# Tiles placed at 64-byte multiples, and the router's work redistributed, in a two-layer attention and expert kernel

## The chip, the core and the metric

One core of a Trainium2 chip. The metric is the device time of one execution in microseconds; smaller is better. Engines: TensorE (matmuls, "PE"), VectorE ("DVE"), ScalarE ("ACT"), GpSimd ("POOL"), and SyncE ("SP"), which issues most DMAs. Each runs its own instructions in order and waits on semaphores.

## What is computed

Four stages, each added to x, with x of shape (4, 1024, 256) in fp32:

```python
x = x + xattn0(layernorm(x), ctx_768)    # 8 heads of 64, 77 context rows
x = x + ffn0(layernorm(x))               # 2 of 8 experts for each batch
x = x + xattn1(layernorm(x), ctx_768)    # 16 heads of 64
x = x + ffn1(layernorm(x))               # 16 experts choose 64 rows each

# ffn0:
seq_rep = hidden_states.mean(axis=1)
probs = softmax(seq_rep @ gate_w)
top_w, top_i = top_k(probs, 2); top_w = top_w / top_w.sum()
out = sum of top_w[j] * (gelu(h @ w1[e] + b1[e]) @ w2[e] + b2[e]) over the two e = top_i[j]
```

## The kernel before

A tile is 128 rows of x; a batch has eight (NT = 8, TPC = 4 is half a batch). All of x stays in SBUF (x_res). Exact products are made from operands split into a high part rounded to fp32r and a low rest: hi x hi, lo x hi, hi x lo, three matmuls for one.

**Order.** Each engine's block of a phase is a hand-written loop over steps s, with lags (LAG_T, LAG_AV, LAG_RES and so on) that say how many steps later a part of unit u comes. A unit is one tile of queries for eight heads.

**First attention** (a0, 32 units, `attention_phase`). TensorE makes scores (L676), transposes the normalised exponentials (L686, L688) and multiplies by v (L698). DVE takes the maximum (L849) and subtracts it (L856), sums the exponentials (L861), adds the result to x (L874) and takes statistics (L878, L882). ACT does exp (L765) and copies the transposes out; POOL normalises (L987), forms the low part (L993) and adds a bias (L1000). "setup" turns the next batch's context into g and v during a pass of eight units (L511 to L523, L533 to L543). Raw statistics of batches 2 and 3 are taken in the first and second pass (L568, L572).

**Routing of batch 0** lies in the same loop. `router_sum` (L884) adds x * rstd over the eight tiles on DVE into the tile acc0, one per step from ROUTER_AT = 17 on. `route_pe` stage 0 sums over partitions, with a matmul by minus ones for the mean (mean_rstd); stages 1 and 2 and ACT's `route_act` turn that into logits. `route_dve` stage 0 subtracts the maximum; ACT takes exp; stage 1 forms probabilities, their top values and indices (route_i) and releases SP; stages 2 and 3 make the weights route_w and the table comb. SP then loads the chosen expert's weights into stage; ACT (`split_hi`, L241) and DVE (`split_lo`, L245) split them in eight pieces. Four tiles of batch 0 are turned ahead for the expert layer (EXTRA = TPC).

**Expert layer** (`ffn0_phase`). A batch has 32 steps: two experts, two halves of 512 rows, eight slices of the hidden width. A step is `hidden` (L1195: six matmuls of 512 columns), gelu on ACT (L1289), `split_hidden` on DVE (L1341, L1343) and, two steps later, `output` (L1212: twelve matmuls of 256 columns). Every eight steps `residual` (L1358) adds the result to x, after POOL's `add_bias` (L1418). `prep` (L1181, L1279, L1330) turns a tile. At the start POOL sums x * rstd of batches 1 to 3 (L1435 to L1442, 24 tiles), and only then adds biases; the routing of these batches (stages at ROUTE_AT = 13 and later) waits for the sums. From step 19 of batch 0 ACT and DVE split weights that were loaded after that routing.

The second attention (a1, 64 units) is the same code with two passes for each batch, without routing. The last stage computes with plain fp32 matmuls (L1618, L1630), a gather and a scatter by indirect DMA (L1796, L1804).

**Places of tiles.** `sb` (L148) allocates a tile behind the last one at a multiple of 32 bytes; nested contexts let tiles share a place.

```python
148	    def sb(self, name, shape, dt=F32, ctx=None):
149	        return (ctx or self.ctx).enter_context(self.nc.sbuf_tensor(name, shape, dt))
```

## Times and profile before

| what | us |
|---|---|
| median of 3 runs | 1093.64 |
| lowest, highest | 1090.84, 1096.4 |
| the profiled execution | 1093.16 |
| its span, first to last instruction | 1091.4 |

The profile is that of one execution. Busy times are of instructions; matmuls are pipelined, so what one costs is read from the distance between the starts of two, or from a run of them in the chain of waits. The granted clock is a share of full speed (2.4 GHz).

### The profile page before, as it was taken

Reading aid. Unit: us, or ns where it says so; the run is one execution under the profiler, and the core shown is the slowest. Engines: PE = TensorE matmul, PEld = TensorE weight load, DVE = VectorE, ACT = ScalarE, POOL = GpSimd, SP = SyncE. Lnnn points to the kernel's source line nnn. Section 1 sums busy time; section 2 is a strip of 40 time slices with the busy share of each in tenths; the row PEclk is TensorE's granted clock in tenths of the full one; section 3 lists DMA queues with packets and bytes.
Section 4 is the critical chain, followed back from the end, with each engine's and each line's share of the span. In section 5 each row is a group of like instructions: output and inputs, shape, how many; then the busy total and the mean of one; then the engine's idle time right before and its main releaser. Section 6 shows DMA issues by size and latency. Waiting matters only on the chain.

```text
span 1091.4 us, 19056 instructions
## 1 busy us (share of the span) xinstructions
PE 999.4 (92%) x7000; PEld 892.8 (82%) x7000; DVE 701.5 (64%) x1513; ACT 484.9 (44%) x1040; POOL 524.1 (48%) x571
## 2 busy tenths in 40 slices
PE   8899998699999999999999799999999997639983
PEld 5699888687899989999999699999999997328773
DVE  3688898885667576666744677877777776451111
ACT  4576555542433233343322555656656653313320
POOL 1577766596020010011000276776776776535875
PEclk9999999999999999999999899999999999859997
DMA  9000002020220220202100000000000001926873
GB/s 304 3 1 2 2 1 78 3 76 1 78 78 2 78 77 2 77 0 78 60 27 1 1 2 1 2 2 2 1 2 2 1 2 48 341 83 155 216 194 44
DMA packets 49123, 57.88 MB, mean 53 GB/s; under 512 B 5000, under 2 KB 45328, under 8 KB 49040
## 3 DMA queue, kind: packets, MB, share of 16 engines
q1 hardware_dynamic: 42896, 48.38, 13.7%
q0 software_dynamic: 6144, 8.39, 4.4%
q8 instruction: 52, 0.85, 0.3%
q14 instruction: 31, 0.25, 0.1%
HBM read 44.18 MB, written 12.58 MB: 52 GB/s over the span
## 4 chain that ended last, share of the span: by engine, by line
PE 61%; POOL 7%; DVE 4%; DMA 3%; issue 3%; ACT 1%; SPq 0%; DVEq 0%; POOLq 0%; ACTq 0%
PE banks L1212 15%; PE banks L1195 14%; PE banks L698 10%; PE banks L676 10%; PE banks L688 2%; POOL out L1804 2%; DMA out<-f1.yo,f1.rows 2%; PE banks L511 2%; PE banks L1618 2%; POOL f0.acc L1442 1%; POOL f0.scaled L1439 1%; PE banks L519 1%; POOL f1.xg L1796 1%; PE banks L686 1%; PE banks L1639 1%
## 5 line engine op out<-in xcount | busy, mean ns | idle before, releaser
L1289 ACT ACTIVATE f0.hid<-banks,f0.b 128x512 f32<-128x512 f32 x128 | 88.1, 688 | 241.4 <-PE banks L1195 233.8
L1212 PE MATMUL banks<-f0.w_hi,f0.h_hi 128*128 128x256 f32 x512 | 147.8, 289 | 1.5 <-DVE f0.h_lo L1343 1.5
L1212 PE MATMUL banks<-f0.w_lo,f0.h_hi 128*128 128x256 f32 x512 | 144.6, 282 | 0.0
L1212 PE MATMUL banks<-f0.w_hi,f0.h_lo 128*128 128x256 f32 x512 | 143.9, 281 | 0.0
L1341 DVE CAST f0.h_hi<-f0.hid 128x512 fp32r<-128x512 f32 x128 | 59.0, 461 | 121.7 <-ACT f0.hid L1289 121.3
L993 POOL TENSOR_TENSOR a1.pT_lo<-a1.pT,a1.pT_hi 128x640 fp32r<-128x640 f32 x64 | 100.3, 1567 | 67.6 <-ACT a1.pT L774 67.6
L130 POOL TENSOR_TENSOR wait_carry<-one 128x1 f32<-128x1 f32 x35 | 7.8, 223 | 252.0 <-DVE f0.xn L1324 136.7
L676 PE MATMUL banks<-g_hi,xT_hi 128*128 128x308 f32 x384 | 123.5, 322 | 1.3 <-DVE xT_lo L838 1.3
L676 PE MATMUL banks<-g_lo,xT_hi 128*128 128x308 f32 x384 | 117.7, 307 | 0.0
L676 PE MATMUL banks<-g_hi,xT_lo 128*128 128x308 f32 x384 | 117.7, 306 | 0.0
L1195 PE MATMUL banks<-xT_hi,f0.w_hi 128*128 128x512 f32 x256 | 102.3, 399 | 1.2 <-issue 1.2
L1212 PEld LDWEIGHTS banks<-f0.w_hi,f0.h_hi 128*128 128x128 f32 x512 | 96.5, 189 | 7.0 <-DVE f0.h_lo L1343 2.0
L987 POOL TENSOR_TENSOR a1.en<-a1.ex,a1.rc 128x512 f32<-128x512 f32 (+1 forms) x128 | 88.3, 711 | 28.3 <-DVE a1.rc L866 27.3
L1195 PE MATMUL banks<-xT_lo,f0.w_hi 128*128 128x512 f32 x256 | 101.8, 398 | 0.0
L1212 PEld LDWEIGHTS banks<-f0.w_hi,f0.h_lo 128*128 128x128 f32 x512 | 97.8, 191 | 4.5
L1195 PE MATMUL banks<-xT_hi,f0.w_lo 128*128 128x512 f32 x256 | 101.4, 396 | 0.0
L698 PE MATMUL banks<-v_hi,a1.pT_hi 128*128 128x256 f32 x320 | 95.6, 299 | 1.9 <-POOL a1.pT_lo L993 1.9
L1343 DVE TENSOR_TENSOR f0.h_lo<-f0.hid,f0.h_hi 128x512 fp32r<-128x512 f32 x128 | 93.6, 731 | 4.4
L1212 PEld LDWEIGHTS banks<-f0.w_lo,f0.h_hi 128*128 128x128 f32 x512 | 96.2, 188 | 0.0
L698 PE MATMUL banks<-v_lo,a1.pT_hi 128*128 128x256 f32 x320 | 90.3, 282 | 0.0
L698 PE MATMUL banks<-v_hi,a1.pT_lo 128*128 128x256 f32 x320 | 90.2, 282 | 0.0
L676 PEld LDWEIGHTS banks<-g_hi,xT_hi 128*128 128x128 f32 x384 | 73.4, 191 | 2.6 <-DVE xT_lo L838 1.8
(229 smaller groups left out, 2687.9 us busy)
## 6 DMA issues: line engine op xcount, KB each, us to landing
stage<-f_w SPq DMA_DIRECT2D x16, 1024.0 KB, 6.4
f1.w<-f_w SPq DMA_DIRECT2D x48, 256.0 KB, 4.1
x_res<-x_in SPq DMA_DIRECT2D x4, 1024.0 KB, 12.5
xn_rows<-f1.xn SPq DMA_DIRECT2D x4, 1024.0 KB, 5.6
out<-x_res SPq DMA_DIRECT2D x4, 1024.0 KB, 10.4
stage<-a_wqT SPq DMA_DIRECT2D x1, 1024.0 KB, 5.8
stage<-a_wo SPq DMA_DIRECT2D x1, 1024.0 KB, 8.4
w_next<-a_wk SPq DMA_DIRECT2D x1, 768.0 KB, 6.6
```

Source lines behind the costliest of these rows:

```text
L511: mm = pe.matmul(pr.bank[banks[odd]][:, bass.ts(r, NC)], wqT[rows, g * GP + r, bass.ts(j, P)], kT[rows, g * GP + r, bass.ts(b, NC)], start ...
L676: mm = pe.matmul(score_bank[u % 2][:, half, :], xt[:, kd, bass.ts(t, P)], gm[p][:, kd, bass.ts(half, HALF)], start=(i == 0), stop=(i == 3 ...
L688: mm = pe.transpose(probT_bank[:, bass.ts(c, P)], now[:, bass.ts(c, P)], pr.ident[:])
L698: mm = pe.matmul(av_bank[:, 0:D], pt[:, u % 2, bass.ts(c, P)], vm[p][:, c, :], start=(i == 0), stop=(i == 3 * NCH - 1))
L987: ins = pool.tensor_tensor(part.rearrange("p (h j) -> p h j", j=width)[:, :, 0:hi - lo], e3[:, :, lo:hi], rc[:, u % 2, :].unsqueeze(2).to_ ...
L993: pool.tensor_tensor(pT_lo[:, u % 2, :], pT[:, u % 2, :], pT_hi[:, u % 2, :].bitcast(F32), ALU.subtract).then_inc(pT_lo_done, 1)
L1195: mm = pe.matmul(h_bank[i % 2][:], w1_of(wt, j, kd, f), xt[:, kd, bass.ts(c, CHK)], start=(n == 0), stop=(n == 3 * KD - 1))
L1212: mm = pe.matmul(y_of(i, t), ht[:, i % RING, bass.ts(t, P)], w2_of(wt, j, f), start=(f == 0 and n == 0 and t % 2 == 0), stop=(f == FT - 1 ...
L1289: act.activation(hid[:, i % 2, :], h_bank[i % 2][:], ACT.Gelu, bias=b1[:, j, f:f + 1]).then_inc(gelu_done, 1)
L1341: dve.tensor_copy(h_hi[:, i % RING, :], hid[:, i % 2, :]).then_inc(h_hi_done, 1)
L1343: dve.tensor_tensor(h_lo[:, i % RING, :], hid[:, i % 2, :], h_hi[:, i % RING, :].bitcast(F32), ALU.subtract).then_inc(h_lo_done, 1)
L1618: mm = pe.matmul(dst[:, bass.ts(m, GT)], weights(e, n, kd, m * P, m * P + P), act_in(n, e)[:, bass.ts(kd, GT)], start=(kd == 0), stop=(kd ...
```

## The change

1. `sb` adds 32 bytes behind a tile whose size is an odd multiple of 32 bytes, and all phases allocate through it.
2. acc0 and `router_sum` are gone. For batch 0, `route_pe` stage 0 multiplies each of the eight tiles of x by its column of rstd, accumulated in PSUM: eight matmuls of 256 columns in place of two.
3. `route_dve` takes the top values (best) and indices from the logits in stage 0 and releases SP there; the subtraction for exp is stage 1, the probabilities stage 2. In the first attention stage 0 comes at step 24, stage 1 at 32, ACT's exp at 33, stages 2 and 3 at 36. In the expert layer stages 0 and 1 both come at step 16.
4. ROUTE_AT goes from 25 to 23, SPLIT_AT from 29 to 28; DVE splits two pieces in each of steps 32 to 35 in place of one in each of steps 32 to 39.
5. Five tiles are turned ahead (TURNED0); the expert layer's step 0 has no prep, and its first `normalise` comes behind `split_hidden(0)`.

The core of the diff (the same substitution of `pr.sb` in the other phases, and the passing on of new arguments, are left out):

```diff
@@ -33,6 +34,7 @@
 TAILS = 32
+HALF_LINE = 8
@@ -46,6 +48,7 @@
 JOBS0 = TOPK0
+TURNED0 = TPC + 1
@@ -111,8 +114,6 @@
-        self.acc = self.sb("acc0", [P, 2, D])
-        self.acc_done = self.sem("acc0_done")
@@ -146,7 +147,12 @@
     def sb(self, name, shape, dt=F32, ctx=None):
-        return (ctx or self.ctx).enter_context(self.nc.sbuf_tensor(name, shape, dt))
+
+        ctx = ctx or self.ctx
+        tile = ctx.enter_context(self.nc.sbuf_tensor(name, shape, dt))
+        if -(-math.prod(shape[1:]) // HALF_LINE) % 2:
+            ctx.enter_context(self.nc.sbuf_tensor(f"{name}.rest", [P, HALF_LINE], F32))
+        return tile
@@ -178,7 +184,7 @@
         self.topi = sb("topi", [P, B, 8])
-        self.neg = sb("neg", [P, B])
+        self.best = sb("best", [P, B, 8])
@@ -207,10 +213,10 @@
         dve.sem_inc(self.y_read, READ_CR0)
-        dve.sem_inc(self.xn_ready, TPC)
-        dve.sem_inc(self.xT_written, TPC)
-        dve.sem_inc(self.xT_hi_done, TPC)
-        dve.sem_inc(self.xT_lo_done, TPC + 2)
+        dve.sem_inc(self.xn_ready, TURNED0)
+        dve.sem_inc(self.xT_written, TURNED0)
+        dve.sem_inc(self.xT_hi_done, TURNED0)
+        dve.sem_inc(self.xT_lo_done, TURNED0 + 2)
@@ -255,11 +261,12 @@
             for b in range(lo, hi):
-                for half in range(2):
-                    pe.matmul(half_of(b)[0:1, :], self.ones[:], sums(b, half), start=(half == 0), stop=False)
+                for k, (weight, rows) in enumerate(sums(b)):
+                    pe.matmul(half_of(b)[0:1, :], weight, rows, start=(k == 0), stop=False)
@@ -311,9 +318,16 @@
             dve.wait_ge(self.routed_copy, 3 * n + 3)
-            self.then(dve, dve.tensor_reduce(self.neg[:, part], self.lg[:, part, :], AX_X, ALU.max))
-            dve.tensor_tensor(ez[:, part, :], self.lg[:, part, :], each(self.neg), ALU.subtract).then_inc(self.exp_ready, 1)
+            for b in range(lo, hi):
+                ins = dve.max(self.best[:, b, :], self.lg[:, b, :])
+            self.then(dve, ins)
+            for b in range(lo, hi):
+                ins = dve.max_index(self.pr.route_i[:, b, :], self.best[:, b, :], self.lg[:, b, :])
+            ins.then_inc(self.routed, 1)
         if stage == 1:
+            dve.tensor_tensor(ez[:, part, :], self.lg[:, part, :], self.best[:, part, 0:1].to_broadcast([P, hi - lo, E0]),
+                              ALU.subtract).then_inc(self.exp_ready, 1)
+        if stage == 2:
@@ -321,11 +335,7 @@
             self.then(dve, ins)
-            for b in range(lo, hi):
-                ins = dve.max_index(self.pr.route_i[:, b, :], top[:, b, :], probs[:, b, :])
-            ins.then_inc(self.routed, 1)
             dve.wait_ge(self.routed, n + 1)
-        if stage == 2:
@@ -352,8 +362,8 @@
-    EXTRA = TPC if front else 0
-    ROUTER_AT, ROUTE_AT, SPLIT_AT = 2 * NT + 1, 3 * NT + 1, 3 * NT + 5
+    EXTRA = TURNED0 if front else 0
+    ROUTE_AT, SPLIT_AT = 3 * NT - 1, 3 * NT + 4
@@ -718,9 +728,10 @@
                 if stage == 0:
-                    pe.wait_ge(pr.acc_done, NT)
-                front.route_pe(pe, 0, stage, 0, 1, route_bank, lambda b, half: pr.acc[:, half, :], lambda b: pr.row0[:],
-                               lambda b: pr.meanT0[:], pr.bank[MISC[0]])
+                    pe.wait_ge(rstd_done, 1)
+                    pe.wait_ge(res_done, NT)
+                front.route_pe(pe, 0, stage, 0, 1, route_bank, lambda b: [(pr.rstd[:, t:t + 1], pr.x[:, t, :]) for t in range(NT)],
+                               lambda b: pr.row0[:], lambda b: pr.meanT0[:], pr.bank[MISC[0]])
@@ -804,29 +815,31 @@
-            for s in range(UNITS + LAG_T):
+            for s in range(max(UNITS + LAG_T, len(uses))):
...
                     misc(*uses[s][0]["prep"])
+                if prep_due(s + AHEAD + 2):
+                    normalise(act, s + AHEAD + 2)
                 if s < UNITS:
-                    if prep_due(s + AHEAD + 2):
-                        normalise(act, s + AHEAD + 2)
...
                         misc(*uses[s][0]["setup"])
-                if s >= LAG_T:
+                if LAG_T <= s < UNITS + LAG_T:
...
                     exp(s)
-                if front and s - ROUTE_AT in (0, 1):
-                    route(2 * (s - ROUTE_AT) + 1)
+                if front and s == ROUTE_AT:
+                    route(1)
+                if front and s == UNITS + 1:
+                    route(3)
...
             if front:
-                for piece in range(UNITS + LAG_T - SPLIT_AT, PIECES0):
+                for piece in range(len(uses) - SPLIT_AT, PIECES0):
@@ -880,17 +893,6 @@
-
-            def router_sum(t):
-                if t == 0:
-                    dve.wait_ge(rstd_done, 1)
-                to, xt, r = pr.acc[:, t % 2, :], pr.x[:, t, :], pr.rstd[:, t:t + 1]
-                if t < 2:
-                    dve.tensor_scalar(to, xt, r, None, ALU.mult).then_inc(pr.acc_done, 1)
-                else:
-                    dve.wait_ge(pr.acc_done, t - 1)
-                    dve.scalar_tensor_tensor(out=to, in0=xt, scalar=r, in1=to, op0=ALU.mult,
-                                             op1=ALU.add).then_inc(pr.acc_done, 1)
@@ -946,27 +948,23 @@
                     exp_rec(s - 1)
-                if front and s == ROUTE_AT + 2:
-                    front.route_dve(dve, 0, 1, 0, 1)
...
                     score_sub(s)
-                if front and 0 <= s - ROUTER_AT < NT:
-                    router_sum(s - ROUTER_AT)
-                if front and s == ROUTER_AT:
+                if front and s == ROUTE_AT - 2:
+                    dve.wait_ge(rstd_done, 1)
...
                     front.route_dve(dve, 0, 0, 0, 1)
-                if front and s == ROUTE_AT + 3:
-                    dve.wait_ge(front.const_in, 48)
-                    for stage in (2, 3):
-                        front.route_dve(dve, 0, stage, 0, 1)
-                if front and UNITS <= s < UNITS + PIECES0:
-                    split_lo(s - UNITS)
+                if front and s == UNITS:
+                    front.route_dve(dve, 0, 1, 0, 1)
+                if front and UNITS <= s < UNITS + PIECES0 // 2:
+                    for piece in (0, 1):
+                        split_lo(2 * (s - UNITS) + piece)
@@ -975,6 +973,10 @@
                         take_mean(dve, b)
+                if front and s == UNITS + LAG_RES:
+                    dve.wait_ge(front.const_in, 48)
+                    for stage in (2, 3):
+                        front.route_dve(dve, 0, stage, 0, 1)
@@ -1134,10 +1136,10 @@
-        def preps_of_step(i, last):
+        def preps_of_step(i, first, last):
...
             if i < TPC:
-                return [TPC + i]
+                return [] if first and TPC + i < TURNED0 else [TPC + i]
@@ -1379,23 +1381,25 @@
-            normalise(0, TPC)
...
                         if first:
+                            if i == 0:
+                                normalise(0, TURNED0)
...
                                     combT_copy(n)
-                            stage = i - ROUTE_AT - 3
-                            if 0 <= stage < 4:
-                                fr.route_dve(dve, 1, stage, 1, B)
-                        for t in preps_of_step(i, last):
+                            if i == ROUTE_AT + 3:
+                                for stage in (0, 1):
+                                    fr.route_dve(dve, 1, stage, 1, B)
+                            if i - ROUTE_AT - 4 in (0, 1):
+                                fr.route_dve(dve, 1, i - ROUTE_AT - 2, 1, B)
+                        for t in preps_of_step(i, first, last):
```

## Rows read from the trace of the kernel before

**Rows 1.** The page, part 1: busy us (share of the span) x instructions.

```profile
PE 999.4 (92%) x7000; PEld 892.8 (82%) x7000; DVE 701.5 (64%) x1513; ACT 484.9 (44%) x1040; POOL 524.1 (48%) x571
```

**Rows 2.** Busy time by stretch: from:to, length, each engine, granted clock, DMA share, GB/s.

```profile
120.00:160.00 40.00, 36.11 (x275) 32.93 (x274) 35.59 (x73) 22.30 (x52) 27.54 (x30) 0.96 0.00 1
...
297.00:600.00 303.00, 303.00 (x1953) 274.19 (x1953) 190.19 (x419) 102.13 (x175) 30.88 (x54) 1.00 0.13 43
600.00:906.00 306.00, 299.97 (x2460) 280.78 (x2459) 229.59 (x451) 177.91 (x413) 206.43 (x220) 0.98 0.01 1
...
187.00:191.00 4.00, 3.94 (x20) 3.97 (x21) 3.44 (x8) 1.28 (x3) 2.73 (x3) 0.58 0.01 3
```

**Rows 3.** The chain of waits in the first expert layer: start us, us, what.

```profile
312.01 1.43 PE banks L1212 x12
313.44 1.39 PE banks L1195 x6
```

**Rows 4.** The same chain in the second attention, and in the last stage.

```profile
640.16 1.70 PE banks L676 x12
...
704.72 1.79 PE banks L698 x15
...
979.80 3.46 PE banks L1618 x16
```

**Rows 5.** TensorE in order of time: start us, us, engine, line, operation.

```profile
187.41 0.42 PE L698 MATMUL banks<-v_hi,a0.pT_lo 128*128 128x256 f32 x1
...
188.48 0.41 PE L698 MATMUL banks<-v_hi,a0.pT_hi 128*128 128x256 f32 x1
```

**Rows 6.** VectorE in order of time, line L856, which marks a unit.

```profile
37.44 0.79 DVE L856 TENSOR_TENSOR a0.ex<-banks,a0.mx 128x616 f32<-128x616 f32 x1
...
75.37 0.79 DVE L856 TENSOR_TENSOR a0.ex<-banks,a0.mx 128x616 f32<-128x616 f32 x1
...
115.05 0.79 DVE L856 TENSOR_TENSOR a0.ex<-banks,a0.mx 128x616 f32<-128x616 f32 x1
...
160.71 0.80 DVE L856 TENSOR_TENSOR a0.ex<-banks,a0.mx 128x616 f32<-128x616 f32 x1
...
197.98 0.80 DVE L856 TENSOR_TENSOR a0.ex<-banks,a0.mx 128x616 f32<-128x616 f32 x1
```

**Rows 7.** Groups by line, forms kept apart: busy us, mean ns of one.

```profile
L892 DVE SCALAR_TENSOR_TENSOR acc<-x_res,rstd,acc 128x256 f32<-128x256 f32 x6 | 9.0, 1504 | 0.0
```

**Rows 8.** VectorE in order of time, routing of the first batch, and a split.

```profile
172.50 0.16 DVE L314 TENSOR_REDUCE f0.neg<-f0.logits 128x1 f32<-128x8 f32 x1 [0.84 <-ACT f0.logits L294]
172.69 1.37 DVE L315 TENSOR_TENSOR f0.ez<-f0.logits,f0.neg 128x8 f32<-128x8 f32 x1
...
182.48 0.80 DVE L856 TENSOR_TENSOR a0.ex<-banks,a0.mx 128x616 f32<-128x616 f32 x1
...
183.27 1.52 DVE L330 TENSOR_TENSOR f0.pair<-f0.top 128x1 f32<-128x1 f32 x1
...
214.62 0.66 DVE L245 TENSOR_TENSOR f0.w_lo<-stage,f0.w_hi 128x512 fp32r<-128x512 f32 x1
```

**Rows 9.** POOL in order of time, at the hand-over.

```profile
216.54 1.73 POOL L1005 TENSOR_TENSOR rstd<-a0.ve,a0.power 128x8 f32<-128x8 f32 x1 [7.63 <-DVE a0.ve L902]
...
218.41 0.61 POOL L1435 TENSOR_TENSOR f0.acc<-x_res,rstd 128x256 f32<-128x256 f32 x1
```

**Rows 10.** VectorE in order of time, first residual of the expert layer.

```profile
256.40 0.48 DVE L1358 SCALAR_TENSOR_TENSOR x_res<-banks,route_w,x_res 128x256 f32<-128x256 f32 x1 [4.99 <-POOL x_res L1418]
```

**Rows 11.** The chain of waits from 270 to 298 us.

```profile
275.09 0.19 DVE f0.ez L315
...
281.14 5.13 DMA stage<-f_w
...
292.45 2.56 PE banks L1212 x12
```

**Rows 12.** TensorE in order of time at the bias matmuls.

```profile
290.89 0.48 PE L1237 MATMUL banks<-f0.b,f0.combT 8*128 8x256 f32 x1 [0.60 <-DVE f0.combT L1379]
```

More of the change, by code:

```diff
@@ L10 @@
+import math
 from contextlib import ExitStack
@@ L1061, in sb @@
         def sb(nm, shape, dt=F32):
-            return ctx.enter_context(nc.sbuf_tensor(f"f0.{nm}", shape, dt))
+            return pr.sb(f"f0.{nm}", shape, dt, ctx)
         def sem(nm):
@@ L1221, in route @@
                     pe.wait_ge(pool_acc_done, (B - 1) * NT)
-                fr.route_pe(pe, 1, stage, 1, B, lambda b: half_of(1, b), lambda b, half: acc[:, b - 1, half, :],
+                fr.route_pe(pe, 1, stage, 1, B, lambda b: half_of(1, b), lambda b: [(fr.ones[:], acc[:, b - 1, half, :]) for half in range(2)],
                             lambda b: row[:, place(b), :], lambda b: meanT[:, place(b), :, :], t_bank[0])
@@ L1310, in body @@
                             route(i - ROUTE_AT)
-                    for t in preps_of_step(i, last):
+                    for t in preps_of_step(i, first, last):
                         prep(b, t)
```

6 lines of the change are left out of this document (3 added, 3 removed).

## The prediction

> **What bounds the kernel now.** I read the page's busy shares first, then the busy times by stage, then single rows of each stage. The page says TensorE 92% of the span and VectorE 64% [rows 1]. The windows say where that is so: from 297 to 600 us (first expert layer) TensorE is busy for all 303.00 us, from 600 to 906 us (second attention) for 299.97 of 306, and between 120 and 160 us (first attention) it is 36.11 of 40, with VectorE at 35.59 [rows 2]. So from 297 to 906 us only what a matmul itself costs counts. In the first attention VectorE shares the bound. Between the two lies a hand-over (212 to 297 us) in which single waits decide.
>
> **Tiles at multiples of 64 bytes.** Tiles lie one after another in steps of 32 bytes. Adding up the sizes in the order of declaration, x_res to ident end on a multiple of 64, route_w takes 32 bytes, and from there on nearly all large tiles start 32 bytes past one: stage, w_hi, w_lo, g, v, xT, a1.pT and the like. Only x_res, hid, h_hi, h_lo, ex and a few more start on one. After the change all do.
>
> For the other engines I expect nothing. ex has three slots of 2464 bytes, so slot 1 starts 32 bytes off and slots 0 and 2 do not: the subtraction of step 24 (slot 0) and those of steps 28 and 31 (slot 1) take 0.80 us alike [rows 6, 8]. The DMAs I set at nothing too, since one row of stage or f1.w is over 1 KB long; no row here tests it.
>
> TensorE is the question. Twelve matmuls of 256 columns take 1.43 us and six of 512 take 1.39 us [rows 3], twelve of 308 take 1.70 us and fifteen of 256 take 1.79 us [rows 4]: 119.2, 231.7, 141.7 and 119.3 ns each. The streamed operands (w, xT, v) all start 32 bytes off a multiple of 64, so 256 columns (1024 bytes) touch 17 lines of 64 bytes and 512 touch 33. g's four slices start at 32, 0, 48 and 16 bytes off and touch 20 lines each, before and after alike. Per line touched this gives 7.01, 7.02, 7.08 and 7.02 ns: close to proportional. The rival reading, a fixed cost and a rate, goes through 256 and 512 columns with 0.44 ns per column and 6.7 ns, and gives 142.1 for 308; the line reading gives 140.4; measured 141.7. This doesn't settle it. What speaks for lines: at granted clock 0.58 on average, so mostly at 1.2 GHz, 256 columns take (188.48 - 187.41) / 5 = 214 ns [rows 5], which is 256 / 1.2 GHz and nothing more, and the plain fp32 matmuls of the last stage, on tiles just as misplaced, take 3.46 / 16 = 216 ns for 256 columns [rows 4]. So the extra shows only where operands are asked for fastest, as it would if reading them were the limit. The stationary side doesn't matter by these rows: L1212 has h on a multiple, L698 has pT off it, and both take 119 ns.
>
> If a line costs 7.02 ns, each matmul of 256 or 512 columns saves one. A step of the expert layer has 18 of them: 0.126 us. Of its 128 steps I count the 115 from step 13 of the first batch on (before that POOL sets the pace, below): 14.5 us. The second attention has 64 units x 15 = 960: 6.7 us. The first attention's I leave at 0.2 us. **Sum 21.4 us; the other end is 0.** I take 21.4.
>
> The Trainium skill speaks against this edit: its page "SBUF — State Buffer", section Specifications, has cachelines of 16 bytes with a penalty for each crossing. A shift by 32 bytes crosses as many of these, and the sum would hold 0 for this part; that is the second case below. The page "TensorE: Matmul & The Clock Gate", section Back-to-back issue gap, has N / 2.4 + 2.5 ns, so 109 and 216 ns; by it more than one line would be left to win.
>
> **First attention.** The subtraction L856 marks a unit. First pass 37.44 to 75.37, second 115.05 - 75.37 = 39.7, third 160.71 - 115.05 = 45.7, last seven units 197.98 - 160.71 = 37.3 us [rows 6]. The third pass carries the router's eight sums on VectorE; six of them take 1504 ns on average [rows 7]. It has no statistics of a raw batch, which the first and second passes have. Without the sums I take the first pass's 37.9, plus 0.9 for the copies of mean (step 17), 0.6 for the mean_rstd pair, and for routing at step 23, 2.0: some 0.7 for the waits, as now two units later, and six more fp32 matmuls of 216 ns [rows 4] = 1.3 us. That is 41.4: **-4.3 us**. In the last seven units the routing now costs a wait of 0.84, a subtraction of 1.37, later 1.52 for a single sum of pairs [rows 8]; with the last of the eight sums at step 24 and the four small operations between, some units run long and the others take 3.9 to 4.6. After, step 24 has the wait, one maximum and one index (some 0.5 together), steps 25 to 30 nothing: 5.3 + 4 x 4.0 + 2 x 4.2 = 29.7: **-7.6 us**. Together -12 us; ends -7 (pass three as long as the second, and half of the second term) and -15.
>
> **Tail.** After the last residual VectorE had five weight splits of 0.66 us left [rows 8]; at two a step more of them fall into its earlier waits and two are left: -2.0. In their place stand eleven small probability operations at step 36 and the subtraction at step 32: 0.16 to 0.2 each with some 0.03 between when POOL is idle, up to 1.52 when it isn't [rows 8, 11]; I take 2.8 together. They are ahead of the last statistics, hence of POOL's rstd (216.54) and of its sums (218.41) [rows 9]. -2.0 + 2.8 = **+0.8 us**, ends -1 and +4 (several at over 1 us). The fifth turned tile lets TensorE run its second hidden product without waiting, but the first residual waits 4.99 us for POOL's bias [rows 10], which is queued behind POOL's sums of batches 1 to 3; so what TensorE gains before 256 us is lost there: 0. The same holds for the experts' weights that arrive some 15 us earlier, and for the next load, which follows the splits: both covered.
>
> **Routing of batches 1 to 3.** The index now comes in step 16 and not 17: where the ez subtraction stood (275.09) come three maxima and three indices, about 0.9 us. So the load that started at 281.14 starts near 277, over 4 us earlier [rows 11]. But TensorE didn't wait for it. What is won is what came of it: ACT's late gelu, the late combT copy, and TensorE's one wait of 0.60 us at 290.89 [rows 12]. After that wait the clock fell: the twelve matmuls took 2.56 instead of 1.43 us [rows 3, 11]. 0.60 + 1.13 = **-1.7**, ends 0 and -2.3 (the six matmuls behind them were slow too). exp now starts 0.8 us later in step 16, beside running matmuls: 0.
>
> **Sum.** The profiled execution took 1093.16 us (span 1091.4), as good as the median of 1093.64. 1093.2 - 21.4 - 12 + 0.8 - 1.7 = **1059**.
>
> **The rivals.**
> 1. Alignment does nothing (the extra is a fixed cost and a rate; the edit moves tiles and no time): 1093.2 - 12 + 0.8 - 1.7 = 1080. For it: the 308 columns lie 0.4 ns from that line and 1.3 from mine. This is also the case in which the change doesn't do what it says.
> 2. Aligned tiles take the whole extra away: 256 columns cost half of the 216 ns that fp32 takes for them, 108, and 512 cost 216: 12 x 11 + 6 x 16 = 0.23 us a step, 26 us for 115, and 960 x 11 = 10.6 us: 37 instead of 21.4, 1044. Against it: one line explains only 7 of the 11 and 16 ns. This is near the skill page's gap named above.
> 3. Slower: with both operands of L1212, L698 and L1195 at the same offset, the two reads of a matmul could collide on lines where they now alternate, and each matmul gains 7 ns instead of losing them. Of 18 x 115 + 960 = 3030 matmuls that is +21 us: 1093.2 - 12.9 + 21 = 1101. It decides from 12.9 / 3030 = 4.3 ns a matmul on. Against it: L698 has both off by 32 and is no slower than L1212, which doesn't.
> 4. The first attention stays as it is, since TensorE's first router stage (nine matmuls ahead of ACT's exp) costs what the eight sums cost: with lines 1071, without 1092.
>
> **How the numbers follow.** Forecast (lines and attention) 0.55; rival 1 0.28; rival 2 0.05; rival 3 0.04; rival 4 0.08, a third of it without lines. The forecast's own ends: 1055 to 1068. For 8 in 10 the range must take in rival 1 with its ends (1076 to 1085): **1053 to 1084**. A measurement of this kernel tells some 0.5% (5.5 us) from no change: faster 0.93, within 0.03, slower 0.04.
>
> **What would show it.** Lines: L1195's six in 1.35 us and L1212's twelve in 1.35, L676's twelve unchanged at 1.70; if all stay, rival 1. Attention: step 16 to step 24 in 41 us and seven units in 30. Tail: from the last subtraction to POOL's first sum 21 us. Routing: the load issued 4 us after gelu of step 16, no wait of TensorE at the bias matmuls. What would make it wrong is above all a price per line that isn't there, and next small operations of VectorE that stay slow in step 36.

## The result and the profile after

The changed kernel takes 1077.82 us (median of 4 runs, 1076.55 to 1079.81) beside 1093.13 before: a ratio of 0.9859, 95% interval 0.983 to 0.9889. That is 15.3 us less; 34 were forecast. Measured a second time (after_again) it took 1080.22 beside 1093.41, ratio 0.9871 (0.9852 to 0.9891). Its page, part 1, and the busy times by stretch, which answer to [rows 1, 2]:

```profile
PE 989.1 (92%) x7012; PEld 885.7 (82%) x7012; DVE 687.0 (64%) x1506; ACT 484.6 (45%) x1041; POOL 523.9 (49%) x571
```

```profile
120.00:160.00 40.00, 39.99 (x313) 34.80 (x312) 30.61 (x68) 23.64 (x56) 28.90 (x33) 1.00 0.01 1
297.00:600.00 303.00, 300.27 (x1973) 270.87 (x1971) 190.89 (x419) 103.02 (x178) 30.31 (x53) 0.99 0.13 43
600.00:906.00 306.00, 300.14 (x2474) 283.00 (x2471) 230.47 (x459) 177.87 (x417) 214.65 (x226) 0.99 0.01 1
```

From 120 to 160 us TensorE is now busy for 39.99 of 40 us (36.11 before) and VectorE for 30.61 (35.59); in the profile of the second measurement TensorE is busy for 38.46. The stretch to 600 us now takes in the start of the second attention. The chain of waits, beside [rows 3, 4]:

```profile
291.01 1.39 PE banks L1197 x6
...
292.62 1.42 PE banks L1214 x12
...
614.13 1.77 PE banks L708 x15
616.12 1.70 PE banks L686 x12
```

Six of 512 columns are where they were (1.39), twelve of 308 too (1.70); twelve of 256 went from 1.43 to 1.42 and fifteen from 1.79 to 1.77. VectorE's subtraction, which marks a unit (steps 0, 16, 24 and 31), and GpSimd's first sum, beside [rows 6, 9]:

```profile
37.04 0.79 DVE L869 TENSOR_TENSOR a0.ex<-banks,a0.mx 128x616 f32<-128x616 f32 x1
...
115.98 0.79 DVE L869 TENSOR_TENSOR a0.ex<-banks,a0.mx 128x616 f32<-128x616 f32 x1
...
158.62 0.80 DVE L869 TENSOR_TENSOR a0.ex<-banks,a0.mx 128x616 f32<-128x616 f32 x1
...
189.59 0.80 DVE L869 TENSOR_TENSOR a0.ex<-banks,a0.mx 128x616 f32<-128x616 f32 x1
```

```profile
210.71 1.58 POOL L1439 TENSOR_TENSOR f0.acc<-x_res,rstd 128x256 f32<-128x256 f32 x2
```

Read against the same marks of before, and further on against the starts of VectorE's cast of the hidden tile (the cast of step 32 starts at 324.18 before and 313.55 after), the 15.5 us between the two spans (1091.4, 1075.8) fall like this:

| stretch | before | after | difference | forecast |
|---|---|---|---|---|
| start to step 16 | 115.05 | 115.98 | +0.9 | 0 |
| step 16 to 24 (third pass) | 45.66 | 42.64 | -3.0 | -4.3 |
| step 24 to 31 (seven units) | 37.27 | 30.97 | -6.3 | -7.6 |
| step 31 to GpSimd's first sum (tail) | 20.43 | 21.12 | +0.7 | +0.8 |
| to the cast of expert step 24 (routing of 1 to 3) | 82.17 | 79.43 | -2.7 | -1.7, and lines |
| cast of step 24 to that of step 127 | 296.43 | 293.83 | -2.6 | -13 (103 x 0.126) |
| to the last subtraction of the second attention | 313.95 | 312.15 | -1.8 | -6.7 |
| to the end | 180.41 | 179.73 | -0.7 | 0 |

The +0.9 is the clock. Where its first fall comes only behind step 16, this stretch takes 114.75 (e8_early_probs) to 115.20 us (h3_before_moved), and 115.43 to 117.92 in the profiles with a fall ahead of it. From 36 to 70 us it was granted in full before and 0.95 after (one fall of 3.4 us, from 46.1); before had its own fall of 3.4 us at 125.5, in the third pass. Length, engines and clock of before, then of after:

```profile
36.00:70.00 34.00, 29.61 (x237) 27.02 (x238) 27.73 (x59) 20.98 (x49) 21.41 (x25) 1.00 0.01 2
```

```profile
36.00:70.00 34.00, 29.83 (x229) 27.31 (x229) 27.00 (x58) 19.67 (x45) 20.36 (x24) 0.95 0.01 2
```

### The profile page after: what moved, and what is told of

It reads as the page before. It is cut to its first block, busy times and chain, and to the rows that moved or that the text cites. A ratio compares the mean times of both kernels' runs of the same rounds, so it can differ in the third digit from the quotient of the medians.

```text
span 1075.8 us, 19076 instructions
## 1 busy us (share of the span) xinstructions
PE 989.1 (92%) x7012; PEld 885.7 (82%) x7012; DVE 687.0 (64%) x1506; ACT 484.6 (45%) x1041; POOL 523.9 (49%) x571
## 3 DMA queue, kind: packets, MB, share of 16 engines
q1 hardware_dynamic: 42896, 48.38, 13.9%
## 4 chain that ended last, share of the span: by engine, by line
PE 65%; POOL 6%; DVE 3%; DMA 3%; issue 2%; ACT 1%; DVEq 0%; SPq 0%; POOLq 0%
PE banks L1214 15%; PE banks L1197 15%; PE banks L708 10%; PE banks L686 10%; PE banks L1622 3%; PE banks L698 2%; DMA f1.xg<-xn_rows,f1.rows 2%; PE banks L521 2%; POOL f0.acc L1446 1%; PE banks L529 1%; POOL f0.scaled L1443 1%; PE banks L1634 1%; POOL out L1808 1%; PE banks L696 1%; PE banks L1643 1%
## 5 line engine op out<-in xcount | busy, mean ns | idle before, releaser
L1214 PE MATMUL banks<-f0.w_hi,f0.h_hi 128*128 128x256 f32 x512 | 146.7, 287 | 1.6 <-DVE f0.h_lo L1345 1.6
L1214 PE MATMUL banks<-f0.w_lo,f0.h_hi 128*128 128x256 f32 x512 | 144.0, 281 | 0.0
L1214 PE MATMUL banks<-f0.w_hi,f0.h_lo 128*128 128x256 f32 x512 | 143.8, 281 | 0.0
L686 PE MATMUL banks<-g_lo,xT_hi 128*128 128x308 f32 x384 | 118.2, 308 | 0.0
L1214 PEld LDWEIGHTS banks<-f0.w_hi,f0.h_hi 128*128 128x128 f32 x512 | 96.5, 188 | 7.1 <-DVE f0.h_lo L1345 2.1
L1214 PEld LDWEIGHTS banks<-f0.w_hi,f0.h_lo 128*128 128x128 f32 x512 | 97.6, 191 | 3.5
L708 PE MATMUL banks<-v_hi,a1.pT_hi 128*128 128x256 f32 x320 | 95.0, 297 | 2.0 <-POOL a1.pT_lo L995 2.0
L1214 PEld LDWEIGHTS banks<-f0.w_lo,f0.h_hi 128*128 128x128 f32 x512 | 96.2, 188 | 0.0
L708 PE MATMUL banks<-v_lo,a1.pT_hi 128*128 128x256 f32 x320 | 89.5, 280 | 0.0
L708 PE MATMUL banks<-v_hi,a1.pT_lo 128*128 128x256 f32 x320 | 89.4, 279 | 0.0
```

What stands on the lines that cost most here:

```text
L686: mm = pe.matmul(score_bank[u % 2][:, half, :], xt[:, kd, bass.ts(t, P)], gm[p][:, kd, bass.ts(half, HALF)], start=(i == 0), stop=(i == 3 ...
L708: mm = pe.matmul(av_bank[:, 0:D], pt[:, u % 2, bass.ts(c, P)], vm[p][:, c, :], start=(i == 0), stop=(i == 3 * NCH - 1))
L1214: mm = pe.matmul(y_of(i, t), ht[:, i % RING, bass.ts(t, P)], w2_of(wt, j, f), start=(f == 0 and n == 0 and t % 2 == 0), stop=(f == FT - 1 ...
```

## Experiments on the tiles' places

**Undo the alignment alone** (e1_off), and **do it alone** in the kernel before (e2_aligned):

```diff
-        tile = ctx.enter_context(self.nc.sbuf_tensor(name, shape, dt))
-        if -(-math.prod(shape[1:]) // HALF_LINE) % 2:
-            ctx.enter_context(self.nc.sbuf_tensor(f"{name}.rest", [P, HALF_LINE], F32))
-        return tile
+        return ctx.enter_context(self.nc.sbuf_tensor(name, shape, dt))
```

> The changed kernel with its tiles where the allocator puts them (steps of 32 bytes), all else as changed. Theory from the two traces: a matmul of 256 columns gains 2 ns where its tiles start on a multiple of 64 bytes and those of 308 and 512 gain nothing, so 12 x 2 ns in each of some 115 steps (2.8 us), 960 x 2 ns in the second attention (1.9 us) and 480 x 2 ns in the first (1.0 us) come back: 1077.8 + 5.7 = 1083.5. The forecast's theory, 7 ns per line of 64 bytes: 1077.8 + 21.4 = 1099. Rival, alignment does nothing: 1078.

> The kernel before with aligned tiles and nothing else. Theory of 2 ns per matmul of 256 columns: 1093.1 - 5.7 = 1087.4. The forecast's 7 ns per line: 1072. Alignment does nothing: 1093. If this run gains much more than the run without alignment loses, the parts of the change are not additive.

Measured: 1081.33 us without alignment (ratio to before 0.9897, 0.9879 to 0.9914), which is 3.5 and 1.1 us above the two medians of the changed kernel, and 1092.41 for the aligned kernel before (0.9995, 0.9981 to 1.0008). The price of 7 ns per line is refuted: 1099 and 1072 would have been its times. But the two runs don't agree with a plain 2 ns either: the aligned kernel before gained nothing that can be measured. What differed between the two aligned kernels was where the later tiles lie: the router's tile neg (32 bytes) had become best (128 bytes), and so h started 64 bytes past a multiple of 128 in the kernel before with alignment and on it in the changed one.

So I worked out, for each kernel, where the streamed tile (w for the output matmul L1214, v for the attention's L708) and the stationary one (h, pT) start modulo 128 bytes, and moved them by padding alone:

```diff
+        self.sb("before_stage", [P, 2 * HALF_LINE])
         self.stage = self.sb("stage", [P, STAGE])
...
         self.comb = sb("comb", [P, B, E0])
+        sb("after_comb", [P, 2 * HALF_LINE])
```

g1_swap has only the first of the two (64 bytes; w, v, xT and all later tiles move), g2_both has both (h and pT move by another 64). h1, h2, h4 and h5 have them at 96 and 32, 64 and 96, 96 and 0, 64 and 32 bytes. Beside g1 and g2 the changed kernel ran once more as it is (after_again).

> The changed kernel as it is, beside the next three on the same chip. Expected 1077.8 like the first time, a matmul of the output stage (h with w, 256 columns) at 117.1 ns as in the two aligned runs of the first call that keep the change's last tiles (117.07 and 117.13), not at the 117.6 of its first profile, if the half nanosecond is a matter of the chip; the steps 32 to 96 of the expert layer then take 91.07 x 2 = 182.1 us.

> The changed kernel with 64 bytes of padding ahead of stage, so every later tile moves by 64 bytes and all stay on multiples of 64: the streamed w, v, xT go from 64 past a multiple of 128 to 0, the stationary h and pT from 0 to 64. In the runs so far the output matmul took 119.8, 119.2, 119.3 and 117.1 ns with (w, h) at (32, 64), (64, 64), (32, 32) and (64, 0) past a multiple of 128, the attention's 119.2, 118.2, 117.7 and 117.6 with (v, pT) at (32, 32), (64, 64), (32, 0) and (64, 0). Theory S, the stationary tile must start on a multiple of 128 bytes: both back to 119.2 and 118.2, while the scores (stationary xT) and the hidden matmuls (stationary w1), now on a multiple of 128, gain up to 2 ns from 141.5 and 232; per step 12 x 2 ns lost and 6 x 2 won: 1077.8 + 2.8 - 1.4 + 0.6 - 1.5 = 1078.5. Theory R, the two operands must not start on the same offset within 128 bytes: (0, 64) is as good as (64, 0), 117.1, and 1077.8 stays. Theory M, only the streamed one counts: below 117.1.

> The same with 64 more bytes after the router's last tile, so that w, v, xT and h, pT all start on multiples of 128. Theory S: output and attention matmuls at 117.1 and 117.6, and hidden and score matmuls up to 2 ns faster: 768 x 2 ns in the expert layer, 768 in the second attention and 384 in the first, 1077.8 - 3.8 = 1074. Theory R: offsets equal, so 119.2 and 118.2 again: 1077.8 + 3.5 = 1081. Theory M: as in the swapped run.

> The changed kernel with padding that puts w, v and xT 32 bytes past a multiple of 128 and leaves h and pT on one: (streamed, stationary) = (32, 0) for the output and the attention matmuls. So far (64, 0) and (0, 64) gave 117.1 to 117.6 ns in both and (32, 0) 117.7 in the attention; (0, 0), (64, 64), (32, 32) gave 118.2 to 119.9, and (32, 64) 119.8 in the output. Theory D, what counts is how far the stationary tile starts past the streamed one, modulo 128 bytes (64 and 96 good, 0 and 32 bad), and not the multiple of 64: output at 117.3, attention at 117.7, the whole as the changed kernel, 1079 (mean of its two medians, 1077.8 and 1080.2). Rival, output matmuls want both tiles on multiples of 64: output back at 119.3, 1082.

> The changed kernel with w, v and xT on multiples of 128 bytes and h and pT 32 past one: (0, 32). Theory D: a distance of 32 is bad as in the kernel before, output 119.5, attention 118.5 to 119.3, the whole 1079 + 3.5 to 5 = 1083. Rival, bad is only an equal offset, and the (32, 64) of the kernel before was slow of another cause: 117.3 and 117.6, 1079.

> The changed kernel at (streamed, stationary) = (32, 96) past a multiple of 128: distance 64, neither on a multiple of 64. Theory D: output 117.1, attention 117.6, as at the other distances of 64, and the whole 1078 to 1080. If w at 32 gave the hidden matmuls their 229.2 ns: 229 here too and 1077. If h on a multiple of 128 did: 232. Rival to D, the stationary tile on a multiple of 64: output 119.3, 1082.

> The changed kernel at (0, 96): distance 96, the streamed tile on a multiple of 128. Theory D: output 117.4, attention 116.7 to 117.7. If a distance of 96 is better than 64 also for the hidden matmuls: 229.2 ns and 1077. If h on a multiple of 128 gave those: 232 and 1079.

And in the kernel before, which keeps its streamed tiles 32 past a multiple of 128, only the stationary ones are moved (h3_before_moved):

```diff
+        sb("before_h", [P, 16])
         h_hi = sb("h_hi", [P, RING, CHK], F32R)
...
+        sb("before_pT_hi", [P, 24])
         pT_hi = sb("pT_hi", [P, 2, PW], F32R)
```

> The kernel before with 64 bytes of padding ahead of h_hi and 96 ahead of pT_hi, nothing else: h, pT_hi and pT_lo now start on multiples of 128 bytes, w, v, xT stay 32 past one; distances of 96 where they were 32 (output) and 0 (attention). Theory D: output matmul from 119.8 to 117.4 ns, attention from 119.2 to 117.7 or 116.7: 12 x 2.4 x 115 = 3.3 us and 1440 x 1.5 to 2.5 = 2.2 to 3.6 us; if the hidden matmuls fall from 232.7 to 229.2 as at (32, 0) in the changed kernel, 690 x 3.5 = 2.4 us more: 1093.1 - 5.5 to 9.3 = 1084 to 1088. Rival, the gain belongs to the changed kernel's schedule, since alignment alone gave the kernel before 1 us: 1092.

All of them in one table (in it "streamed" is the operand whose columns pass through the array, "stationary" the one that is loaded ahead). The matmul columns are means of the spacing from one start to the next within a group (some 1370 output, 1240 attention and 630 hidden matmuls in each trace; spacings over one and a half times the median, where the clock was half, are left out); "64 steps" is the time from the start of the cast of expert step 32 to that of step 96, and "55 units" that from subtraction 8 to subtraction 63 of the second attention. Offsets are (streamed, stationary); the distance is stationary minus streamed, modulo 128.

| kernel | output: offsets, distance | ns | 64 steps, us | attention: offsets, distance | ns | 55 units, us | hidden, ns | median, us |
|---|---|---|---|---|---|---|---|---|
| before | (32, 64) 32 | 119.8 | 184.37 | (32, 32) 0 | 119.2 | 257.77 | 232.7 | 1093.1 |
| e2_aligned | (64, 64) 0 | 119.2 | 183.83 | (64, 64) 0 | 118.2 | 256.72 | 232.7 | 1092.4 |
| h3_before_moved | (32, 0) 96 | 116.9 | 182.02 | (32, 0) 96 | 118.4 | 257.38 | 231.5 | 1089.9 |
| after | (64, 0) 64 | 117.6 | 182.77 | (64, 0) 64 | 117.6 | 256.56 | 232.1 | 1077.8, 1080.2 |
| e1_off | (32, 32) 0 | 119.3 | 184.04 | (32, 0) 96 | 117.7 | 256.60 | 232.2 | 1081.3 |
| g1_swap | (0, 64) 64 | 117.1 | 182.13 | (0, 64) 64 | 117.6 | 256.54 | 232.1 | 1077.9 |
| g2_both | (0, 0) 0 | 119.9 | 184.10 | (0, 0) 0 | 119.3 | 257.84 | 230.0 | 1087.2 |
| h1_off32 | (32, 0) 96 | 117.4 | 181.60 | (32, 0) 96 | 116.7 | 255.59 | 229.2 | 1077.0 |
| h2_stat32 | (0, 32) 32 | 119.8 | 184.37 | (0, 32) 32 | 118.2 | 256.93 | 231.9 | 1081.5 |
| h4_32_96 | (32, 96) 64 | 117.1 | 182.13 | (32, 96) 64 | 117.1 | 255.92 | 232.1 | 1077.1 |
| h5_0_96 | (0, 96) 96 | 117.5 | 181.60 | (0, 96) 96 | 116.8 | 255.65 | 229.2 | 1074.9 |

The output matmul sorts by distance without an exception: 116.9 to 117.6 ns at 64 and 96, 119.2 to 119.9 at 0 and 32. Whether a tile starts on a multiple of 64 says nothing: h1 and h4 stream from 32 past one and are among the fastest, g2 has all of these tiles on multiples of 128 and has the slowest matmuls. Between g1 and g2 only the stationary tiles and those behind them move, and the output matmul goes from 117.1 to 119.9 ns. The casts of steps 32 and 96 show it without averages. First h5_0_96, then g2_both:

```profile
312.82 0.43 DVE L1345 CAST f0.h_hi<-f0.hid 128x512 fp32r<-128x512 f32 x1 [1.73 <-ACT f0.hid L1293]
...
494.42 0.43 DVE L1345 CAST f0.h_hi<-f0.hid 128x512 fp32r<-128x512 f32 x1 [1.68 <-ACT f0.hid L1293]
```

```profile
316.13 0.43 DVE L1345 CAST f0.h_hi<-f0.hid 128x512 fp32r<-128x512 f32 x1 [1.76 <-ACT f0.hid L1293]
...
500.23 0.43 DVE L1345 CAST f0.h_hi<-f0.hid 128x512 fp32r<-128x512 f32 x1 [1.71 <-ACT f0.hid L1293]
```

181.60 against 184.10 us for the same 64 steps, by padding. The chain of waits of h5_0_96, then of g2_both, has it step by step, with six hidden matmuls between the groups of twelve:

```profile
449.61 1.37 PE banks L1199 x6
450.98 1.41 PE banks L1216 x12
```

```profile
450.57 1.44 PE banks L1216 x12
452.01 1.38 PE banks L1199 x6
```

In the kernel before, the same casts, as it is and then with the stationary tiles moved (h3_before_moved):

```profile
324.18 0.43 DVE L1341 CAST f0.h_hi<-f0.hid 128x512 fp32r<-128x512 f32 x1 [1.77 <-ACT f0.hid L1289]
...
508.55 0.43 DVE L1341 CAST f0.h_hi<-f0.hid 128x512 fp32r<-128x512 f32 x1 [1.72 <-ACT f0.hid L1289]
```

```profile
323.81 0.43 DVE L1343 CAST f0.h_hi<-f0.hid 128x512 fp32r<-128x512 f32 x1 [1.74 <-ACT f0.hid L1291]
...
505.84 0.43 DVE L1343 CAST f0.h_hi<-f0.hid 128x512 fp32r<-128x512 f32 x1 [1.68 <-ACT f0.hid L1291]
```

The move alone takes 184.37 - 182.02 = 2.35 us out of 64 steps and 3.4 out of the whole (1089.92, ratio 0.9964, 0.9951 to 0.9976). That is less than was expected (1084 to 1088) and more than its rival (1092): the output matmul did what was expected (116.9 ns), but the attention gained 0.8 ns and not 1.5 to 2.5, and the hidden matmuls 1.2 and not 3.5. The aligned kernel before had distances of 0 in both, so its output matmul stayed among the slow ones (119.2).

**Against what was expected.** after_again was to show 117.1 ns and 1077.8 us and showed 117.6 and 1080.2. For g1, g2, h1, h2, h4 and h5 the theory that held in the output matmul each time is that of the distance (R, then D). Their medians lie at what it gave or up to 2 us below, but for g2: 1087.2 in place of 1081. Its profiled execution took 1083.1, 5.4 more than the changed kernel's; its four slowest took 1086.7 to 1088.4 with less of the clock granted over the whole (0.962 to 0.964, against 0.969 in the profiled one), and of those there is no trace. So not all of 7 to 9 us is the price of the matmuls.

The Trainium skill's page "SBUF — State Buffer" (section "A bandwidth-pool intuition that's wrong (but worth ruling out)") has a second, independent read port for the loading of weights. Taken as no interaction at all between the two operands, that isn't what these runs show: the same matmuls differ by up to 2.8 ns (117.1 and 119.9) as the stationary tile moves against the streamed one.

**What stays open here.** Why the distance matters is not shown, and distances between the multiples of 32 weren't tried. The attention matmul doesn't sort by it: h3 at a distance of 96 takes 118.4 ns, e2_aligned at 0 and h2 at 32 take 118.2. Its offsets (32, 0) gave 117.7 (e1_off), 116.7 (h1) and 118.4 (h3); other tiles differ in place between them. Still, the six kernels at 117.7 ns or less have distances of 64 and 96, and the slowest two a distance of 0. The hidden matmuls' 229 to 230 ns in h1, h5 and g2 go neither with the distance, nor with w's place, nor with h on a multiple of 128 (after has it, at 232). And at identical addresses the changed kernel had 117.6 ns and 182.77 us both times, where four variants of it that differ in the routing or the turned tiles (e5, e6, e7 and e8, below) had 117.1 and 182.13. So something besides the places of tiles moves the output matmul by 0.5 ns.

## Experiments on the first attention

**VectorE's eight sums back** (e3_sums), with the routing at step 25 as before:

```diff
-    ROUTE_AT, SPLIT_AT = 3 * NT - 1, 3 * NT + 4
+    ROUTER_AT, ROUTE_AT, SPLIT_AT = 2 * NT + 1, 3 * NT + 1, 3 * NT + 5
...
-                    pe.wait_ge(rstd_done, 1)
-                    pe.wait_ge(res_done, NT)
-                front.route_pe(pe, 0, stage, 0, 1, route_bank, lambda b: [(pr.rstd[:, t:t + 1], pr.x[:, t, :]) for t in range(NT)],
+                    pe.wait_ge(pr.acc_done, NT)
+                front.route_pe(pe, 0, stage, 0, 1, route_bank, lambda b: [(front.ones[:], pr.acc[:, half, :]) for half in range(2)],
...
+                if front and 0 <= s - ROUTER_AT < NT:
+                    router_sum(s - ROUTER_AT)
```

> The changed kernel with the eight sums over the first batch's tokens back on VectorE (steps 17 to 24) and the routing back at step 25; index from logits, late probabilities, two splits a step and alignment stay. Theory A, the sums on VectorE are the cost: subtraction of step 16 to that of step 24 takes 45.5 us again (42.6 now), the seven units after it 34 (31.0 now), the whole 1077.8 + 6 = 1084. Rival B, the gain of the last seven units is all from the probabilities taken out of them: 45.5 and 31.5, the whole 1081. Rival C, TensorE's own sums cost as much as VectorE's: 1078.

Measured: 1081.49 us (0.9902, 0.9883 to 0.9921). Step 16 to 24 takes 44.07 us and the seven units 32.28; none of the three theories had both. The changed kernel's third pass takes 42.64 us in its first profile and 44.04 in its second (after_again), and the 1.4 between them lies in the unit of step 17, 5.80 and 7.32 us. One small VectorE operation in it takes 0.34 or 1.60 us; the first profile, then the second, then what GpSimd does in the second:

```profile
121.64 0.34 DVE L588 TENSOR_SCALAR a0.bare_ve<-a0.bare_mv 128x8 f32<-128x8 f32 x1
```

```profile
122.20 1.60 DVE L588 TENSOR_SCALAR a0.bare_ve<-a0.bare_mv 128x8 f32<-128x8 f32 x1
```

```profile
122.20 1.56 POOL L995 TENSOR_TENSOR a0.pT_lo<-a0.pT,a0.pT_hi 128x640 fp32r<-128x640 f32 x1
```

So in the third pass TensorE's sums save 1.4 us against VectorE's in one execution and nothing in the other; in the units behind it the run with VectorE's sums, whose routing comes two steps later, takes 1.3 us more than either profile (30.97, 30.88). The rest of before's 45.66 was the clock's fall at 125.5: e2_aligned and e3_sums, with the same VectorE work and no fall there, have 44.09 and 44.07. What TensorE's sums cost stands in the changed kernel's own trace, TensorE in order of time in step 23:

```profile
148.52 3.61 PE L269 MATMUL banks<-x_res,rstd 128*1 128x256 f32 x16
151.97 0.59 PE L270 MATMUL banks<-f0.minus_ones,f0.mean_rstd_sum 128*1 128x256 f32 x2
152.49 0.33 PE L696 MATMUL banks<-ident,a0.en 128*128 128x128 f32 x1
```

Nine plain fp32 matmuls leave 18 records and take 152.49 - 148.52 = 3.97 us, 0.44 each. The 216 ns of [rows 4] is a record, and a plain fp32 matmul of 256 columns has two. The Trainium skill counts four passes through the array for true fp32 ("FP8 and Floating Point Precision", TensorE Precision Notes), and 4 x 256 columns at 2.4 GHz are an estimated 427 ns; the trace agrees, with 441.

**The probabilities early again** (e8_early_probs): exp in step 24, the small operations in steps 25 and 26, as before; all else as changed.

```diff
                 if front and s == ROUTE_AT + 1:
                     front.route_dve(dve, 0, 0, 0, 1)
-                if front and s == UNITS:
                     front.route_dve(dve, 0, 1, 0, 1)
+                if front and s == ROUTE_AT + 3:
+                    dve.wait_ge(front.const_in, 48)
+                    front.route_dve(dve, 0, 3, 0, 1)
```

(stage 2 goes ahead of the maximum of step ROUTE_AT + 2, and ScalarE's exp follows the unit's in step 24.)

> The changed kernel with exp and the probabilities of the first batch early again: subtraction and exp at step 24, the small operations at steps 25 and 26; sums on TensorE, index from logits, two splits a step stay. Theory: the seven units after the subtraction of step 24, 31.0 us now, take 33 to 35, as VectorE waits for ScalarE's exp (the kernel before had one unit of 7.70 us there where the run with VectorE's sums has 4.76), and the tail (last subtraction to GpSimd's first sum, 21.1 us) loses 1.4 to 2.8: together +0.5 to +2.5, 1080 to 1081.5. Rival: the seven units stay at 31 and only the tail shortens: 1077.5.

Measured: 1082.80 us (0.9908, 0.9894 to 0.9922), slower than expected. The seven units take 37.34 us in place of 30.97 (33 to 35 were expected), and the tail 18.95 in place of 21.12. The expectation was that VectorE would wait for ScalarE's exp; it didn't, and was held up by its own small operations instead. VectorE in order of time, within the unit of step 24, then GpSimd, then TensorE:

```profile
162.83 1.07 DVE L334 TENSOR_TENSOR f0.probs<-f0.ez,f0.rtot 128x8 f32<-128x8 f32 x1
163.94 0.17 DVE L336 MAX8 f0.top<-f0.probs 128x8 f32<-128x8 f32 x1
164.14 1.61 DVE L339 CAST f0.topi<-route_i 128x8 f32<-128x8 uint32 x1
165.67 0.75 DVE L340 TENSOR_TENSOR f0.pair<-f0.top 128x1 f32<-128x1 f32 x1
```

```profile
162.82 1.39 POOL L987 TENSOR_TENSOR a0.en<-a0.ex,a0.rc 128x512 f32<-128x512 f32 x2
164.16 1.57 POOL L993 TENSOR_TENSOR a0.pT_lo<-a0.pT,a0.pT_hi 128x640 fp32r<-128x640 f32 x1
165.66 0.74 POOL L1000 TENSOR_TENSOR x_res<-x_res,a0.bo 128x256 f32<-128x256 f32 x1
```

```profile
168.58 0.30 PE L696 MATMUL banks<-ident,a0.en 128*128 128x128 f32 x1 [3.22 <-issue]
```

The cast of eight numbers takes 1.61 us, as long as GpSimd's operation beside it (164.16 to 165.73); in the changed kernel's tail the same cast takes 0.17. The unit takes 10.30 us (4.76 in the changed kernel), and TensorE idles for 3.22 us, up to 168.58; then its clock falls, at 169.8, for 3.4 us. Late probabilities are thus worth 6.4 us in the units, the clock's fall included, and cost 2.2 in the tail, where the same operations run at 0.16 to 0.17 (205.19 to 206.46 in the changed kernel):

```profile
205.19 0.16 DVE L332 TENSOR_REDUCE f0.tot<-f0.ez 128x1 f32<-128x8 f32 x1
...
206.46 0.16 DVE L342 TENSOR_TENSOR route_w<-f0.top,f0.rpair 128x2 f32<-128x2 f32 x1
```

**Sums as columns** (e7_columns), to make the 3.97 us cheaper: x stationary, one column streamed. The copy of the row of sums and the matmuls that spread it go with it.

```diff
+                for kd in range(KD):
+                    col = half_of(0)[:, kd:kd + 1]
+                    for t in range(NT):
+                        pe.matmul(col, self.pr.x[:, t, bass.ts(kd, P)], self.pr.rstd[:, t:t + 1], start=(t == 0), stop=False)
+                    mm = pe.matmul(col, self.minus[:, 0:P], self.mr_sum[:, 0:1], start=False, stop=True)
```

> The changed kernel with the first batch's sums taken as columns: the tile of x is the stationary operand, rstd (one column) the streamed one, 18 matmuls of one column in place of nine of 256; the row, its copy and the two matmuls that spread it go, ScalarE spreads the column while it copies. Theory: in the first attention's third pass TensorE sets the pace (unit of step 23: 8.32 us, in which the nine fp32 matmuls take 3.97 us, two records of 0.22 us each, and the spreading 0.7 us with a wait), so cheap matmuls there shorten the unit by 2.5 to 3.5 us: 1075. Rival: each of the 36 weight loads of fp32 costs as much as the 0.22 us it replaces (then 36 x 0.22 = 7.9 us, the unit 4 us longer, 1081). Second rival: VectorE is late by then, and the unit shortens by 1 us at most.

Measured: 1081.29 us (0.9885, 0.9868 to 0.9902), no gain; the unit of step 23 takes 10.55 us in place of 8.32. TensorE there:

```profile
151.66 1.84 PE L271 MATMUL banks<-rstd,x_res 128*128 128x1 f32 x16
153.37 0.36 PE L272 MATMUL banks<-f0.mean_rstd_sum,f0.minus_ones 128*128 128x1 f32 x2
153.59 3.19 PE L271 MATMUL banks<-rstd,x_res 128*128 128x1 f32 x16
156.64 0.56 PE L272 MATMUL banks<-f0.mean_rstd_sum,f0.minus_ones 128*128 128x1 f32 x2
```

A record with one streamed column still takes 1.84 / 16 = 0.115 us, half of the 0.22 of one with 256 columns, so at full clock 36 of them would cost 4 us, as much as the nine. Then the granted clock fell to 0.50 (154.0 to 160.8 us) and the second sixteen took 3.19. So the rival that expected no gain from the loads came, at half its price.

## Experiments on the rest

**The index of batches 1 to 3 late** (e5_late_index), from the probabilities, as before:

```diff
                             if i == ROUTE_AT + 3:
-                                for stage in (0, 1):
-                                    fr.route_dve(dve, 1, stage, 1, B)
+                                fr.route_dve(dve, 1, 1, 1, B)
```

(the maximum moves into stage 1, the three indices into stage 2.)

> The changed kernel with the experts of batches 1 to 3 chosen from the probabilities, as before; the first batch's from logits. Theory: the next weights start some 4 us later, TensorE waits 0.6 us for the bias matmuls and its clock falls behind that for 1.1 to 1.8 us: +1.7 to +2.4, so 1079.5 to 1080.2. Rival: the wait of 0.6 us was of another cause (the copy of the transposed weights behind VectorE's queue), and the time stays at 1078.

Measured: 1081.01 us (0.9888, 0.987 to 0.9907). The load starts at 275.15 us and not at 268.75, and TensorE waits again; then the changed kernel at the same matmuls:

```profile
284.66 1.56 PE L1246 MATMUL banks<-f0.b,f0.combT 8*128 8x256 f32 x6 [0.52 <-DVE f0.combT L1388]
```

```profile
282.07 1.56 PE L1239 MATMUL banks<-f0.b,f0.combT 8*128 8x256 f32 x6
```

From the cast of step 16 to that of step 24 it takes 24.91 us against 24.32 (and 26.76 before): the wait is back, 0.6 us, but the clock stays full behind it. The profiled executions differ by 3.4 us (1081.13, 1077.72), and only 0.6 of it belongs to the index; 1.5 us lie in the unit of step 17, before the edit has any effect (7.32 us, as in the second profile of the changed kernel above). The median, 1081.01, is 0.8 us above the changed kernel's second.

**Four turned tiles** (e6_four): `TURNED0 = TPC`.

> The changed kernel with four tiles turned ahead in the first attention in place of five. Forecast's theory: the first residual of the expert layer waits for GpSimd's bias in either, so nothing, 1079. Rival: TensorE's second hidden product has to wait for the fifth tile, and what it gains before is not lost at the residual: +0.5 to +1.5, 1080.

Measured: 1078.41 us (0.9871, 0.9856 to 0.9886): between the two medians of the changed kernel, as forecast; from the end of GpSimd's last sum to the cast of step 24 it takes 42.79 us against 42.50.

## Why the prediction was wrong

**Tiles at multiples of 64 bytes, -21.4: this is the step that failed.** "If a line costs 7.02 ns" had no line behind it. That four rows gave the same quotient was a coincidence of 17, 20 and 33 with a price per column that is almost constant (0.45 to 0.47 ns); the alternative in the prediction's own text, a fixed cost and a rate, described the same four numbers, and the 512-column row, which should have fallen to 1.35, stayed at 1.39. Both stretches in which lines were to count gained little: -2.6 us in the 103 steps from step 24, and -1.8 to the last subtraction of the second attention, of which the 55 units show 1.2 (the second profile has 313.53 us for that stretch, only 0.4 less than before). And not by the lines, but by where the change happened to put the stationary tiles. e1_off separates the two: taking the alignment away gives back 2.1 of the 2.6 us (295.91 against 293.83) as the distance of h and w falls from 64 to 0, and nothing in the second attention (55 units in 256.60 against 256.56), where pT had moved already because best is larger than neg. The alignment is thus worth 1 to 3.5 us of the whole, and not 21.4. The stated absence of an effect of the stationary side was the second error: it rested on L1212 and L698 both taking 119 ns, which were both bad places, distance 32 and 0.

**Rival 1 (1080) is the case that came**, though the edit does do something: e1_off, the change without alignment, took 1081.3. The stated range held 1077.8 only because it was widened for this rival; the forecast's own ends were 1055 to 1068. **Rival 2** fell with the lines. **Rival 3** named a real thing, that the two operands' places interact, but at the wrong period, since the change's offsets, equal modulo 64, are 64 apart modulo 128 and fast, and at the wrong size: g2_both has them equal modulo 128, and its output matmul takes 119.9 ns, no more than before's 119.8 and not 7 more.

**First attention, -12: the sum came to -9.3, and two terms were mis-sized.** The third pass: -4.3 forecast, -3.0 measured. 1.6 of the 3.0 is the clock's fall at 125.5, which the prediction read as work and which the changed execution had at 46.1 instead; the other 1.4 is gone in the second profile (44.04 us). "Six more fp32 matmuls of 216 ns" are six of 441, 2.6 us and not 1.3. That would make 42.7 of the forecast 41.4, near the first profile's 42.6, but no run takes this term alone. The same misreading stands in what spoke for lines: 216 ns is one of two records of a plain fp32 matmul and not the time of 256 columns passed once. **Rival 4** was right that in this pass TensorE's sums cost nearly what the eight sums cost, and wrong that the first attention stays: the seven units gained. The seven units: -7.6 forecast, -6.3 measured (30.97 against 29.7). The first took 4.76 us where 5.3 was assumed, the other six 4.1 to 4.6, 26.2 together, where 24.4 was. That the probabilities' small operations are what made them long was right, by e8_early_probs. The stated end of -7 doesn't come out of its own words: a third pass as long as the second is -6.0 and half of the second term -3.8, together -9.8.

**Tail, +0.8: measured +0.7**, by the operations at 0.16 to 0.17 us as assumed. **Routing, -1.7: measured some -2.4** (24.32 against 26.76 us from step 16 to 24): the wait of 0.60 and the slow matmuls behind it, the end of -2.3 and not the middle. That a wait of 0.52 us in e5_late_index left the clock full shows that the clock's part doesn't follow from the wait alone; so 0.6 of the 2.4 is the earlier index by that run, and what kept the clock up is not shown. **Turned tiles, 0**: right, by e6_four. **DMAs, 0**: no run takes them alone; the packets of the hardware queue took 13.7% of 1091.4 us before and 13.9% of 1075.8 after, 149.5 us in both.

## What to carry to other kernels

Before a price per something is multiplied by 3000, change that something alone: e1_off and e2_aligned refuted 7 ns a line, g1_swap and g2_both showed with one and two padding tiles what moved instead, and a fit through four rows did neither. On a TensorE-bound kernel, try the stationary tiles 64 to 96 bytes past the streamed ones, modulo 128: here it is worth 1.6 to 3.0 ns of each output matmul, and less, and not each time, in the attention. **h5_0_96, the change with 64 and 32 bytes of padding, beats both kernels** with 1074.87 us (ratio to before 0.9823, 0.9806 to 0.9841); the slowest of its five runs took 1075.13 and the fastest of the changed kernel's eight 1076.55. Two of five runs of h1_off32, with the same matmul times, came as low (1073.73, 1073.76). A few tiny VectorE operations belong where GpSimd is idle, even if that is on the path.

## What the runs showed that I had not expected

- Places of the two operands' tiles relative to each other, modulo 128 bytes, matter for the output matmul: 116.9 to 119.9 ns, and 181.60 to 184.37 us per 64 steps.
- A plain fp32 matmul of 256 columns takes 441 ns in two records, and one of a single column still 0.115 us per record.
- An eight-element cast took 1.61 us beside GpSimd and 0.17 without it, and another small operation took 0.34 or 1.60 us in two executions of the same kernel.
